# A graph layer's setup rearranged: node tiles among the edge groups, clearing on another engine, small sums and weight loads moved

## The chip, the cores and the metric

The kernel runs on one core of one Trainium2 chip. The metric is device time in microseconds (us), the median of three runs. Engine names follow the profile: PE is TensorE's matmul, PEld its weight load, DVE is VectorE, ACT ScalarE, POOL GpSimd, SP SyncE, which here only issues DMAs; a trailing q (SPq) is an engine's instruction queue.

## The reference

One message-passing layer over 3125 nodes of 256 features and 53125 edges, sorted by their first index, hidden width 512:

```python
h = jnp.maximum(_layernorm(x, axis=-1), 0.0)
msg_input = jnp.concatenate([h[i_idx], h[j_idx], edge_features], axis=-1)
messages = jax.nn.relu(msg_input @ mW1 + mb1) @ mW2 + mb2
aggregated = jax.ops.segment_sum(messages, i_idx, num_segments=N)
u = jax.nn.relu(jnp.concatenate([h, aggregated], axis=-1) @ uW1 + ub1)
return x + h + u @ uW2 + ub2
```

## The kernel before

All five engines run their own instruction streams, written out by hand; they are ordered only by semaphores (`wait_ge`, `then_inc`).

**Nodes** are cut into 25 tiles of 125 (`NT`, `NP`). The edges are sorted on the chip into blocks of 4 per node tile and written as records to DRAM, in 29 groups (`NG`, the last a third as long), and then taken 256 at a time as 240 pairs of half tiles (`NPAIR`).

**Stage 1, up to 156.8 us.** SP loads indices, x tiles and weights. PE multiplies the message's second matrix with the update's first (`upd_dram`, stored by ACT). DVE computes from the source indices how many edges each group has in each tile (`cells_b`, done at 31.3 us), then waits for PE's column sums of them (`cells_summed`, L1075 to L1079), and works out positions with long scans (L821) and additions (L825, L828). Beside it run 14 node tiles (`FRONT`). A node tile t is `slot(t)` on DVE (scales of t+2, statistics of t+4, which needs the x tile in SBUF), `node_part(t)` on ACT (root for t+4, normalised h of t+2, copies of PE's results, stores of B and U), `node_part(t)` on PE (transposes of t+1, then B, U and A by three groups of fp32 matmuls), `node_part(t)` on POOL (x+h, L456) and `low_A(t-1)` (L461, the lower half of A, needs ACT's copies of A), and `turn_over(t)` on SP (load of x tile t+5 once the sum of tile t-1 is stored, then the store of this tile's sum). Six x tiles are in flight (`XR`).

The ends of the record area must be zero. SP fills its tail with one DMA of 2112 KB (L367, `tail_zeroed`). When DVE knows the last pair of each node tile (`last_pair_set`), SP zeroes 13 of them and POOL 12, each in a loop (`zero_last_pairs`, L329 to L334), both standing behind tile 2 of stage 1. DVE and POOL wait for all 25 before the groups (L469 to L471, L875 to L877), because the source of the zeros lies under the one-hots, and the scatters follow.

**Stage 2, to 408.4 us.** For each group s, DVE makes up to 15 one-hots (L889) and the masked payload (L901), PE sorts by matmul (L1070, 60 matmuls), ACT stages the result (`stage_bank`), DVE finishes it (`finish_stage`) two groups later, and POOL scatters it (L485, 4 indirect DMAs). The other 11 node tiles stand in the odd groups 1 to 21 by `tile_after`. The accumulator S shares its memory with all of this; it is cleared in three parts at the end (`S_zeroed`): ACT (L622) and DVE (L924) clear the two halves of the one-hots, POOL the rest (L482), ahead of its scatters of group 27.

**Stage 3, to 1149.6 us.** Per pair: record load (SP), two gathers of B rows (POOL, L499), one-hots (DVE), transposes and matmuls with A (PE, L1111, L1113), the addition of the gathered rows (DVE, L955), relu in high and low parts (ACT, DVE), sums into S (PE, DVE).

**Stage 4.** SP loads the update weights (`w_upd`, 1 MB, over `w_in`) and the output weights (`w_out`, 0.5 MB, over `w_node`), then per tile U, x+h and counts. Per tile: DVE copies the sums (L977), PE transposes them (L1163), ACT copies, PE multiplies (L1180), DVE adds U (L1000), ACT applies relu (L666), PE multiplies with `w_out` (L1171), DVE adds and ACT stores. PE waits for both weight loads together (`upd_loaded` at 32) before its first transpose.

Of the kernel before, what the change touches and what calls it, by code (L numbers as in the profile page):

```python
# [6 lines left out]
def gnn_layer_kernel(nc, x, src, dst, edge_attr, mW1, mb1, mW2, mb2, uW1, ub1, uW2, ub2, out):  # L7
# [50 lines left out]
    def tile_after(s):  # L58
        t = FRONT + (s - 1) // 2
        return t if s % 2 == 1 and t < NT else None  # L60
# [9 lines left out]
    with ctx:  # L70
# [119 lines left out]
        x_t = x_more + [carve(NP, D), x_ring[0:NP, 0, :]]  # L190
# [79 lines left out]
        upd_loaded = sem("upd_loaded")  # L270
# [58 lines left out]
        def zero_last_pairs(eng, share, first, last):  # L329
            eng.wait_ge(last_pair_set, 1)  # L330
            eng.wait_ge(tail_zeroed, 16)
            with eng.Fori(first, last) as i:
                k = eng.value_load(last_pair[0:1, ds(i, 1)], min_val=0, max_val=NPAIR + NT - 1)
                eng.dma_start(pair_v[ds(k, 1), :, :].rearrange("j p w -> p (j w)"), zero).then_inc(zeroed[share], 16)  # L334

        @block.sync
        def _(sp):
# [72 lines left out]
            over_pairs(sp, load_records)  # L410
# [7 lines left out]
            sp.dma_start(w_out, uW2.rearrange("(k p) h -> p k h", p=128)).then_inc(upd_loaded, 16)  # L418
# [21 lines left out]
        def _(pool):  # L440
# [22 lines left out]
            for t in range(FRONT):  # L463
# [3 lines left out]
                if t == 2:  # L467
                    zero_last_pairs(pool, 1, ZSP, NT)
# [3 lines left out]
            for s in range(NG):  # L472
# [33 lines left out]
        def _(act):  # L506
# [177 lines left out]
        def _(dve):  # L684
# [222 lines left out]
            for s in range(NG):  # L907
# [11 lines left out]
            dve.wait_ge(masked_set, NG)  # L919
# [90 lines left out]
        def _(pe):  # L1010
# [20 lines left out]
            pe.wait_ge(w_loaded, 16 * (3 + KH))  # L1031
            pe.wait_ge(we_placed, 16 * (NSLOT + 3))
# [182 lines left out]
```

## Time and profile before

| | us |
|---|---|
| median of 3 runs (lowest, highest) | 1314.34 (1313.89, 1315.07) |
| the profiled execution, its own time | 1314.22 |
| its span, first to last instruction | 1312.6 |
| PE, DVE busy | 1202.7, 1086.1 |
| ACT, POOL busy | 718.1, 703.0 |
| mean granted clock of TensorE | 0.973 |

Busy time counts an engine as busy from the start of an instruction to its end. A wait is the idle time of an engine in front of an instruction, put down to the semaphore that came last. The granted clock is 1.00 for 2.4 GHz and 0.50 for 1.2 GHz.

### The profile page before, as it was taken

The numbers are of one execution on the slowest core, as the hardware profiler recorded it, in microseconds if no ns is written. First come the engines' busy times: TensorE is split into PE (matmuls) and PEld (weight loads), VectorE is DVE, ScalarE is ACT, GpSimd is POOL, SyncE is SP. The second block draws the span as 40 slices with busy tenths as digits, with TensorE's granted clock in tenths as the row PEclk, the third lists the DMA queues.
The fourth block names the chain that finished last, engine by engine and source line by source line (L and its number), as shares of the span: only waits on it lengthen the run. The fifth ranks groups of instructions, "written<-read, shape, count | busy, mean of one in ns | idle before, by whom it ended". The sixth has DMA issues, their size and how long they took to land.

```text
span 1312.6 us, 29704 instructions
## 1 busy us (share of the span) xinstructions
PE 1202.7 (92%) x6818; PEld 803.5 (61%) x6879; DVE 1086.1 (83%) x1959; ACT 718.1 (55%) x2101; POOL 703.0 (54%) x671
## 2 busy tenths in 40 slices
PE   4558999999974999999999999999999999969998
PEld 2225588888872555555555555555555555469997
DVE  7768899999984989989999989989899898824553
ACT  1134455555544666666666666666666666512232
POOL 0136367777777766666666666666666666300000
PEclk9779999999997999999999999999999999979999
DMA  7133433333324766667666676766766668765300
GB/s 215 53 94 113 116 107 123 122 124 117 121 85 133 213 194 195 193 193 197 196 194 194 191 199 196 195 193 190 201 195 193 196 195 172 146 184 166 96 21 27
DMA packets 120587, 204.97 MB, mean 156 GB/s; under 512 B 20381, under 2 KB 80788, under 8 KB 120538
## 3 DMA queue, kind: packets, MB, share of 16 engines
q0 software_dynamic: 44256, 142.09, 38.2%
q1 hardware_dynamic: 65606, 45.22, 12.4%
q10 hardware_dynamic: 10676, 17.05, 4.3%
q8 instruction: 26, 0.43, 0.2%
q14 instruction: 23, 0.19, 0.0%
HBM read 164.63 MB, written 39.52 MB: 156 GB/s over the span
## 4 chain that ended last, share of the span: by engine, by line
PE 71%; DVE 12%; DMA 6%; issue 5%; POOL 3%; ACT 1%; POOLq 1%; SPq 1%; DVEq 0%; ACTq 0%
PE ps L1111 16%; PE ps L1122 13%; PE ps L1070 8%; PE ps L1180 7%; PE ps L1113 7%; PE ps L1128 4%; DVE S L889 4%; PE ps L1126 4%; PE ps L1171 3%; PE ps L1100 3%; PE ps L1102 2%; PE ps L1048 1%; PE ps L1054 1%; PE ps L1058 1%; DMA mid<-B_dram,w_node 1%
## 5 line engine op out<-in xcount | busy, mean ns | idle before, releaser
L1111 PE MATMUL ps<-A,selT 125*128 x960 | 379.7, 477 | 3.1 <-ACT x_ring L631 1.0
L955 DVE TENSOR_TENSOR mid<-ps,mid 128x1024 f32<-128x1024 f32 x240 | 293.9, 1225 | 75.4 <-PE ps L1113 64.1
L499 POOL DMA_INDIRECT mid<-B_dram,w_node x240 | 232.2, 967 | 136.7 <-DVE hid_lo L962 92.8
L499 POOL DMA_INDIRECT mid<-B_dram,rec x240 | 233.7, 974 | 127.0 <-DVE hid_lo L962 76.4
L640 ACT ACTIVATE hid_hi<-mid 128x512 fp32r<-128x512 f32 x240 | 151.6, 632 | 231.0 <-DVE mid L955 231.0
L1122 PE MATMUL ps<-hid,sel 128*125 128x512 f32 x480 | 244.9, 591 | 0.0
L1111 PEld LDWEIGHTS ps<-A,selT 125*128 125x128 f32 x960 | 161.8, 191 | 128.5 <-issue 119.4
L485 POOL DMA_INDIRECT records<-mid,block_row x114 | 156.3, 1371 | 61.5 <-DVE mid L882 32.3
L1070 PE MATMUL ps<-tiles,S 125*128 125x208 bf16 x1690 | 155.3, 253 | 11.4 <-issue 8.7
L1113 PE MATMUL ps<-w_edge,eT 128*128 128x512 bf16 x420 | 164.7, 392 | 0.0
L947 DVE TENSOR_TENSOR S<-S,ps 125x512 f32 x240 | 163.1, 680 | 1.8 <-PE ps L1122 1.8
L962 DVE SCALAR_TENSOR_TENSOR hid_lo<-mid,hid_hi 128x512 fp32r<-128x512 f32 x240 | 164.0, 683 | 0.6 <-ACT hid_hi L640 0.4
L1070 PEld LDWEIGHTS ps<-tiles,S 125*128 125x128 bf16 x1690 | 149.1, 98 | 17.4 <-issue 17.3
L889 DVE TENSOR_SCALAR S<-iotaq,S 125x512 bf16<-125x512 f16 (+1 forms) x425 | 150.7, 425 | 0.1
L641 ACT ACTIVATE hid<-mid 128x512 f32<-128x512 f32 x240 | 147.6, 615 | 0.0
L1126 PE MATMUL ps<-hid_hi,sel 128*125 128x512 f32 x240 | 139.7, 582 | 0.9 <-ACT hid_hi L640 0.9
L1113 PEld LDWEIGHTS ps<-w_edge,eT 128*128 128x128 bf16 x480 | 46.8, 98 | 131.2 <-issue 131.2
L638 ACT CAST sel<-selb 128x256 fp32r<-128x256 bf16 x240 | 102.4, 427 | 0.0
L1122 PEld LDWEIGHTS ps<-hid,sel 128*125 128x125 f32 x480 | 89.1, 186 | 20.2
L1180 PEld LDWEIGHTS ps<-mid,w_in 128*128 128x128 f32 x800 | 96.0, 197 | 3.3 <-ACT mid L653 2.0
L1180 PE MATMUL ps<-mid,w_in 128*128 128x125 f32 x800 | 96.4, 280 | 1.4 <-ACT mid L653 1.4
L1128 PE MATMUL ps<-hid_lo,sel 128*125 128x512 f32 x240 | 95.4, 398 | 1.5 <-DVE hid_lo L962 1.2
(201 smaller groups left out, 1683.4 us busy)
## 6 DMA issues: line engine op xcount, KB each, us to landing
rec<-records SPq DMA_DIRECT2D x120, 66.0 KB
w_node<-records SPq DMA_DIRECT2D x120, 66.0 KB
B_dram<-rec ACTq DMA_DIRECT2D x25, 250.0 KB
U_dram<-selb ACTq DMA_DIRECT2D x25, 250.0 KB
late<-U_dram SPq DMA_DIRECT2D x25, 250.0 KB
mid<-B_dram,rec POOLq DMA_INDIRECT x240, 3.8
mid<-B_dram,w_node POOLq DMA_INDIRECT x240, 3.8
mid<-in_edge_attr_dram SPq DMA_DIRECT2D x28, 117.2 KB
```

The lines of the kernel that those rows point to most:

```text
L485: gp.indirect_dma_start(records[:, :], bass.IndirectOffsetOnAxis(ap=block_row[:, s, k:k + 1], axis=0), staged[:, s % 2, k, :], None).then_ ...
L499: nc.gpsimd.indirect_dma_start(g[:, s % RING, u, :], None, B_dram[:, :], bass.IndirectOffsetOnAxis(ap=rec_i[s][:, u, 0:1], axis=0)).then_i ...
L889: last = v.tensor_scalar(onehot[:, r, k, 0:128 * SETS[s]], iotaq[0:NP, 0:128 * SETS[s]], q_f[:, GC * s + k:GC * s + k + 1], None, ALU.is_e ...
L947: v.tensor_tensor(row, row, S_ps[s % 2], ALU.add).then_inc(S_added, 1)
L955: v.tensor_tensor(g[:, s % RING, :, :], z_ps[s % 2], g[:, s % RING, :, :], ALU.add).then_inc(z_summed, 1)
L962: v.scalar_tensor_tensor(hid_lo[:, s % 2, :], g[:, s % RING, 1, :], 0.0, hid_hi[:, s % 2, :].bitcast(f32), ALU.max, ALU.subtract).then_inc ...
L1070: last = mm(o, onehot[:, r, i, k * 128:(k + 1) * 128], masked[:, r, i, :], start=i == 0, stop=i == c - 1)
L1111: mm(z_ps[b][:, u, :], selT[0:NP, b, u, :], A[:, ds(k, 1), n, :].rearrange("p t h -> p (t h)"), start=n == 0, stop=False)
L1113: last = mm(z_ps[b][:, u, :], eT[:, b, u, :], w_edge[:, :], start=False, stop=True)
L1122: mm(S_ps[b], sel[:, b, 0, 0:NP].bitcast(f32), hid[:, b, :], start=False, stop=True).then_inc(pair_done, 1)
L1126: mm(S_ps[b], sel[:, b, 1, 0:NP], hid_hi[:, b, :], start=True, stop=False)
L1180: last = mm(ps[:, 3, c * NP:(c + 1) * NP], w_upd[:, k, c * 128:(c + 1) * 128], ST[:, k, 0:NP], start=k == 0, stop=k == KH - 1)
```

## The change

1. `tile_after` spreads tiles 14 to 24 over all 29 groups: behind groups 1, 4, 7, 10, 12, 15, 18, 20, 23, 26 and 28.
2. POOL's clearing of S goes to DVE, behind the last group and ahead of the last two `finish_stage`.
3. PE's sums of the cells stand ahead of its wait for the weights.
4. The zeroings of last pairs stand two per tile on SP and one per tile on POOL, from tile 2 on; the large zeroing of the tail stands behind the small weights.
5. The update weights are loaded behind the first eight record loads; the output weights have a semaphore of their own, for which PE waits only at the first output.
6. The x tiles take their six places in another order, and ACT's first copies for the pairs wait for less.

```diff
     def tile_after(s):
-        t = FRONT + (s - 1) // 2
-        return t if s % 2 == 1 and t < NT else None
+        for t in range(FRONT, NT):
+            if s == NG - 1 - (NT - 1 - t) * (NG - 2) // (NT - 1 - FRONT):
+                return t
+        return None
...
-        x_t = x_more + [carve(NP, D), x_ring[0:NP, 0, :]]
+        x_t = [carve(NP, D), x_ring[0:NP, 0, :]] + x_more
...
-        def zero_last_pairs(eng, share, first, last):
-            eng.wait_ge(last_pair_set, 1)
-            eng.wait_ge(tail_zeroed, 16)
-            with eng.Fori(first, last) as i:
-                k = eng.value_load(last_pair[0:1, ds(i, 1)], min_val=0, max_val=NPAIR + NT - 1)
-                eng.dma_start(pair_v[ds(k, 1), :, :].rearrange("j p w -> p (j w)"), zero).then_inc(zeroed[share], 16)
+        def zero_last_pair(eng, share, i):
+            k = eng.value_load(last_pair[0:1, i:i + 1], min_val=0, max_val=NPAIR + NT - 1)
+            eng.dma_start(pair_v[ds(k, 1), :, :].rearrange("j p w -> p (j w)"), zero).then_inc(zeroed[share], 16)
...
             for s in range(3):
                 load_edges(s)
-            sp.wait_ge(zero_set, 1)
-            sp.dma_start(pair_v[MIN_PAIRS:NPAIR, :, :].rearrange("j p w -> p j w"), ...
...
                 sp.dma_start(bias3[k:k + 1, :], we_b[k][DE:DE + 1, :]).then_inc(we_placed, 16)
+            sp.wait_ge(zero_set, 1)
+            sp.dma_start(pair_v[MIN_PAIRS:NPAIR, :, :].rearrange("j p w -> p j w"), ...
...
             for t in range(FRONT):
                 turn_over(t)
                 if t == 2:
-                    zero_last_pairs(sp, 0, 0, ZSP)
+                    sp.wait_ge(last_pair_set, 1)
+                    sp.wait_ge(tail_zeroed, 16)
+                if t >= 2:
+                    for i in range(2 * (t - 2), min(2 * (t - 1), ZSP)):
+                        zero_last_pair(sp, 0, i)
...
-            over_pairs(sp, load_records)
-            sp.wait_ge(cnt_set, 1)
-            sp.dma_start(cnt_dram[:, :], cnt_sb).then_inc(cnt_stored, 16)
+            for j in range(LOADS):
+                load_records(j, j, 0)
+            sp.wait_ge(A_set, NT)
+            sp.wait_ge(B_set, NT)
             for b in range(2):
                 sp.wait_ge(upd_stored[b], 16 * (KH // 2))
             sp.dma_start(w_upd[:, :, :], upd_dram.rearrange("k p h -> p k h")).then_inc(upd_loaded, 16)
+            over_later_pairs(sp, load_records)
+            sp.wait_ge(cnt_set, 1)
+            sp.dma_start(cnt_dram[:, :], cnt_sb).then_inc(cnt_stored, 16)
             sp.wait_ge(transposed, NPAIR)
-            sp.dma_start(w_out, ...).then_inc(upd_loaded, 16)
+            sp.dma_start(w_out, ...).then_inc(out_loaded, 16)
...
                 if t >= 1:
                     low_A(t - 1)
                 if t == 2:
-                    zero_last_pairs(pool, 1, ZSP, NT)
+                    pool.wait_ge(last_pair_set, 1)
+                    pool.wait_ge(tail_zeroed, 16)
+                if t >= 2 and ZSP + t - 2 < NT:
+                    zero_last_pair(pool, 1, ZSP + t - 2)
...
-                if s == NG - 2:
-                    pool.wait_ge(masked_set, NG)
-                    pool.wait_ge(onehot_set, NG)
-                    for r in range(2):
-                        pool.wait_ge(xh_stored[r], 16 * (NT // 2 + 1 - r))
-                    gp.memset(S_flat[:, 2 * Q0:], 0.0).then_inc(S_zeroed, 1)
...
+            for r in range(2):
+                act.wait_ge(xh_stored[r], 16 * ((NT - 1) // 2))
+            evacuate(0, 0)
             act.wait_ge(B_stored, 16 * NT)
             act.wait_ge(U_stored, 16 * NT)
-            for r in range(2):
-                act.wait_ge(xh_stored[r], 16 * (NT // 2 + 1 - r))
-            evacuate(0, 0)
+            act.wait_ge(xh_stored[0], 16 * (NT // 2 + 1))
             over_pairs(act, pair)
...
+            dve.wait_ge(masked_set, NG)
+            for r in range(2):
+                dve.wait_ge(xh_stored[r], 16 * ((NT - 1) // 2))
+            v.memset(S_flat[:, 2 * Q0:], 0.0).then_inc(S_zeroed, 1)
             finish_stage(NG - 2)
             finish_stage(NG - 1)
...
             pe.wait_ge(q_set, 1)
-            pe.wait_ge(w_loaded, 16 * (3 + KH))
-            pe.wait_ge(we_placed, 16 * (NSLOT + 3))
+            pe.wait_ge(cells_set, 1)
+            mm(ps[:, 4, 0:C0], onesb[0:NP, :], cells_b[:, 0:C0], start=True, stop=True)
...
-            pe.wait_ge(cells_set, 1)
-            mm(ps[:, 4, 0:C0], onesb[0:NP, :], cells_b[:, 0:C0], start=True, stop=True)
...
+            pe.wait_ge(w_loaded, 16 * (3 + KH))
+            pe.wait_ge(we_placed, 16 * (NSLOT + 3))
             transpose_h(0)
...
-            pe.wait_ge(upd_loaded, 32)
+            pe.wait_ge(upd_loaded, 16)
...
             def output(t, r):
+                if isinstance(t, int) and t == 0:
+                    pe.wait_ge(out_loaded, 16)
```

PE's four waits for B, A, its lower half and U also move behind the transposes of the first pair.

## Rows read from the trace of the kernel before

**Rows 1.** Waits, whole span: engine and line, releaser: us in total, times, longest.

```profile
DVE stat L697 <- DMA S<-in_x_dram: 20.2, 5, 8.8
DVE S L779 <- PE ps L1079: 7.4, 1, 7.4
```

**Rows 2.** Timeline of stage 1: start us, duration us, engine, line, instruction, idle before it.

```profile
42.87 0.57 PE L1076 MATMUL ps<-mid,onesb 125*128 125x493 bf16 x1 [14.56 <-DMA bias<-S]
...
88.11 0.43 DVE L697 BATCH_NORM_STATS2 stat<-S 125x6 f32<-125x256 f32 x1 [4.74 <-DMA S<-in_x_dram]
...
139.92 0.43 DVE L697 BATCH_NORM_STATS2 stat<-S 125x6 f32<-125x256 f32 x1 [5.43 <-DMA S<-in_x_dram]
```

**Rows 3.** Timeline of SP's queue in stage 1.

```profile
19.93 10.80 SPq L371 DMA_DIRECT2D ub_cols<-in_L_gnn_ub_dram  x1
...
63.24 21.18 SPq L334 DMA_DIRECT2D records<-S  x13
...
96.44 0.27 SPq L340 DMA_DIRECT2D S<-in_x_dram  x1
```

**Rows 4.** Groups by line: busy us, mean ns, then idle us before them.

```profile
L334 POOL DMA_DIRECT2D records<-S x12 | 6.7, 557 | 12.1 <-issue 12.1
```

**Rows 5.** Windows: us, busy PE, PEld, DVE, ACT, POOL, clock, DMA share, GB/s.

```profile
188.00:389.50 201.50, 191.47 (x1732) 164.17 (x1733) 198.84 (x518) 105.94 (x357) 157.75 (x119) 1.00 0.36 118
408.40:416.10 7.70, 4.00 (x15) 2.60 (x16) 1.22 (x3) 1.73 (x7) 4.03 (x4) 0.51 0.57 147
```

**Rows 6.** Timeline of the start of stage 4.

```profile
1150.12 0.43 DVE L977 COPY mid<-S 125x512 f32<-125x512 f32 x1
...
1150.72 0.50 SPq L418 DMA_DIRECT2D w_node<-in_L_gnn_uW_dram  x1
...
1159.02 1.09 PE L1163 MATMUL ps<-ident,mid 125*128 125x125 f32 x4 [9.44 <-DMA w_node<-in_L_gnn_uW_dram]
...
1160.84 6.70 PE L1180 MATMUL ps<-mid,w_in 128*128 128x125 f32 x32 [0.73 <-ACT mid L653]
...
1161.35 0.42 DVE L991 TENSOR_TENSOR late<-late 125x256 f32<-125x256 f32 x1 [0.70 <-DMA late<-cnt_dram]
...
1168.63 3.83 PE L1180 MATMUL ps<-mid,w_in 128*128 128x125 f32 x32 [0.67 <-ACT mid L653]
```

**Rows 7.** Chain that ended last: start us, us, what (tile 14 between two groups).

```profile
188.24 5.51 PE ps L1070 x60
...
199.54 5.46 PE ps L1070 x60
```

**Rows 8.** Timeline of DVE and POOL in a group with a tile.

```profile
213.27 3.39 DVE L889 TENSOR_SCALAR S<-iotaq,S 125x512 bf16<-125x512 f16 x4
...
214.21 0.81 POOL L456 TENSOR_TENSOR hid<-hid 125x256 f32<-125x256 f32 x1
214.99 1.25 POOL L461 TENSOR_TENSOR A<-A 125x512 fp32r<-125x512 f32 x1
```

**Rows 9.** Timeline at the start of the groups.

```profile
156.81 4.02 DVE L889 TENSOR_SCALAR S<-iotaq,S 125x512 bf16<-125x512 f16 x15
...
160.13 1.82 POOL L461 TENSOR_TENSOR A<-A 125x512 fp32r<-125x512 f32 x1 [4.67 <-ACT A L559]
```

**Rows 10.** DMA issues: KB each, median us from issue to landing.

```profile
records<-S SPq DMA_DIRECT2D x1, 2112.0 KB, 16.2
...
records<-S POOLq DMA_DIRECT2D x12, 66.0 KB, 2.0
```

**Rows 11.** Timeline at the end of the groups.

```profile
387.43 6.40 PE L1070 MATMUL ps<-tiles,S 125*128 125x208 bf16 x70 [1.54 <-issue]
...
393.25 4.38 POOL L482 MEMSET S<- 128x5120 f32 x1
...
397.57 3.26 DVE L924 MEMSET S<- 128x3840 f32 x1 [1.28 <-issue]
...
399.07 0.96 POOL L485 DMA_INDIRECT records<-mid,block_row  x1 [0.30 <-issue]
```

More of the change, by code:

```diff
@@ L268, in gnn_layer_kernel @@
                                                          sem("pair_done"), sem("S_added"))
-        upd_loaded = sem("upd_loaded")
+        upd_loaded, out_loaded = sem("upd_loaded"), sem("out_loaded")
         late_loaded = [sem(f"late_loaded{b}") for b in range(2)]
@@ L308, in over_pairs, with over_later_pairs @@
                 step(j, j, 0)
+            over_later_pairs(eng, step)
+        def over_later_pairs(eng, step):
             with eng.Fori(0, (NPAIR - 2 * LOADS) // UNROLL) as i:
@@ L365, in _ @@
                 load_edges(s)
-            sp.wait_ge(zero_set, 1)
-            sp.dma_start(pair_v[MIN_PAIRS:NPAIR, :, :].rearrange("j p w -> p j w"),
-                         zero.rearrange("p (o w) -> p o w", o=1).to_broadcast([128, NPAIR - MIN_PAIRS, 2 * REC])
-                         ).then_inc(tail_zeroed, 16)
             for c in range(KH):
@@ L378, in _ @@
                 sp.dma_start(bias3[k:k + 1, :], we_b[k][DE:DE + 1, :]).then_inc(we_placed, 16)
+            sp.wait_ge(zero_set, 1)
+            sp.dma_start(pair_v[MIN_PAIRS:NPAIR, :, :].rearrange("j p w -> p j w"),
+                         zero.rearrange("p (o w) -> p o w", o=1).to_broadcast([128, NPAIR - MIN_PAIRS, 2 * REC])
+                         ).then_inc(tail_zeroed, 16)
             def turn_over(t):
@@ L416, in _ @@
             sp.dma_start(w_upd[:, :, :], upd_dram.rearrange("k p h -> p k h")).then_inc(upd_loaded, 16)
+            over_later_pairs(sp, load_records)
+            sp.wait_ge(cnt_set, 1)
+            sp.dma_start(cnt_dram[:, :], cnt_sb).then_inc(cnt_stored, 16)
             sp.wait_ge(transposed, NPAIR)
-            sp.dma_start(w_out, uW2.rearrange("(k p) h -> p k h", p=128)).then_inc(upd_loaded, 16)
+            sp.dma_start(w_out, uW2.rearrange("(k p) h -> p k h", p=128)).then_inc(out_loaded, 16)
             sp.wait_ge(z_done, NPAIR)
@@ L918, in _ @@
             dve.wait_ge(we_placed, 16 * (NSLOT + 3))
-            dve.wait_ge(masked_set, NG)
             dve.wait_ge(tail_zeroed, 16)
@@ L1030, in _ @@
             pe.wait_ge(q_set, 1)
-            pe.wait_ge(w_loaded, 16 * (3 + KH))
-            pe.wait_ge(we_placed, 16 * (NSLOT + 3))
+            pe.wait_ge(cells_set, 1)
+            mm(ps[:, 4, 0:C0], onesb[0:NP, :], cells_b[:, 0:C0], start=True, stop=True)
+            mm(ps[:, 6, 0:C1], onesb[0:NP, :], cells_b[:, C0:], start=True, stop=True)
+            mm(ps[0:NP, 6, 256:256 + C1], before, cells_b[:, C0:], start=True, stop=True)
+            mm(ps[0:NP, 7, 0:C0], before, cells_b[:, 0:C0], start=True, stop=True).then_inc(cells_summed, 1)
             def transpose_h(t):
@@ L1073, in group @@
                         last.then_inc(sets_done, 1)
-            pe.wait_ge(cells_set, 1)
-            mm(ps[:, 4, 0:C0], onesb[0:NP, :], cells_b[:, 0:C0], start=True, stop=True)
-            mm(ps[:, 6, 0:C1], onesb[0:NP, :], cells_b[:, C0:], start=True, stop=True)
-            mm(ps[0:NP, 6, 256:256 + C1], before, cells_b[:, C0:], start=True, stop=True)
-            mm(ps[0:NP, 7, 0:C0], before, cells_b[:, 0:C0], start=True, stop=True).then_inc(cells_summed, 1)
+            pe.wait_ge(w_loaded, 16 * (3 + KH))
+            pe.wait_ge(we_placed, 16 * (NSLOT + 3))
             transpose_h(0)
@@ L1089, in _ @@
                     node_part(tile_after(s))
-            pe.wait_ge(order_done, 1)
-            pe.wait_ge(B_set, NT)
-            pe.wait_ge(A_set, NT)
-            pe.wait_ge(A_lo_set, NT)
-            pe.wait_ge(U_set, NT)
             def transposes(j, s):
@@ L1139, in pair @@
                     sums(j - 1, (s - 1) % LOADS, 0)
+            pe.wait_ge(order_done, 1)
             transposes(0, 0)
+            pe.wait_ge(B_set, NT)
+            pe.wait_ge(U_set, NT)
+            pe.wait_ge(A_set, NT)
+            pe.wait_ge(A_lo_set, NT)
             over_pairs(pe, pair)
```

## The prediction

> **What bounds the kernel now.** I read the profile in the order of its stages: the table of windows, the list of waits, the timeline at each border between stages, then the chain that ended last. The profiled execution took 1314.22 us, its span 1312.6 us; the median of the runs is 1314.34 us. The sum is made against 1314.22 and moved by the 0.1 us between them.
>
> There are four stages. Up to 156.8 us VectorE works out the order of the edges, and 14 node tiles run beside it. From 156.8 us come the 29 groups of edges with the other 11 tiles. The 240 pairs run from 408.4 us to about 1149.6 us, TensorE busy nearly throughout; the change touches only their start. Then come the 25 output tiles.
>
> In the first stage VectorE's own order of work sets the pace, and it stands still in three places: 7.4 us for the sums of the cells [rows 1], because TensorE makes them only at 42.87 us, when the last small weight has landed [rows 2]; the wait ends at 44.3, so it began at 36.8. And it waits 20.2 us, five times, for x tiles [rows 1]: 4.7 us for tile 8 and 5.4 us for tile 15 [rows 2], and the longest, 8.8 us, for tile 9. The first two have one cause: SyncE issues its 13 zeroings of last pairs in one piece from 63.2 to 84.4 us, the load of x 8 comes right behind, that of x 9 at 96.4 us [rows 3], because GpSimd, held by its own 12 [rows 4], added tile 3 only then.
>
> In the stage of the groups VectorE is busy 198.8 of 201.5 us and TensorE 191.5 [rows 5]: both are full, VectorE is the fuller. At the end TensorE waits 9.4 us for weights [rows 6].
>
> **Part 1: cells summed early.** VectorE reaches its wait at 36.8 us. TensorE is free for the sums from about 32.2 us on (ScalarE's copy of `q_upd`), and needs 1.4 us for four matmuls (42.87 to 44.24), or about as much at a low clock. So VectorE goes on at 36.9 in place of 44.3 us: **-7.4 us**, all of it on VectorE's chain. TensorE's first tile still waits for the weights; its later ones wait for VectorE, so the cover holds.
>
> **Part 2: zeroings spread over the tiles.** Each SyncE zeroing costs 21.18/13 = 1.63 us [rows 3] and each of GpSimd (6.7+12.1)/12 = 1.57 us [rows 4]. Two per tile on SyncE are 3.3 us, inside a tile's time of 5.8 us on TensorE (193.75 to 199.54 in the chain [rows 7]); one per tile on GpSimd fits too, beside its two additions (0.81 and 1.25 us [rows 8]). So x tiles 8 and 9 are asked for one tile apart, at about 65 and 72 us (tile 2 stored at 62, two zeroings 3.3; then tile 3's addition and store), and wanted at 76.0 and 81.6 (VectorE reached its waits for them at 83.4 and 93.7, less 7.4, the second less 4.7 as well): **-4.7 and -8.8 us**. The wait for tile 15 stays: it comes from VectorE's long operations on the order, behind which tiles queue, and these move as a whole. Between nothing and 5.4 us of it could go; I take nothing.
>
> The price: the last GpSimd zeroing now stands behind tile 12's lower half of A (`low_A(12)`), and VectorE waits for all zeroings before group 0. In the trace VectorE starts group 0 at 156.81, while that addition starts only at 160.13, held till then by ScalarE's copy of A [rows 9]. Addition 1.27 (its length when VectorE is idle; 1.82 beside the one-hots), then 0.9 to get the zeroing out, then 2.0 to land [rows 10]: 160.13+1.27+0.9+2.0 = 164.3. VectorE stands from 156.8 to 164.3: **+7.5 us**. Behind it stands the whole stage of the groups. Bounds: 0, if the zeroing is early enough, and 9.
>
> **Part 3: the large zeroing moved.** 2112 KB land 16.2 us after issue [rows 10], and the next issue of SyncE hung 10.8 us behind it [rows 3]. Now this stands at 41.6 us, ahead of the first store of x. It lands at about 58 us; then come the load of x 6 (58.3, wanted at 64.1) and of x 7 (about 63, wanted at 69.7), each some 3 to 5.5 us long. It fits with 0 to 3 us to spare: **0**, bounds 0 and +5. The zeroings of last pairs need it at about 63: covered.
>
> **Part 4: tiles spread over the groups, tile 24 last.** The total of each engine stays. VectorE pays for a tile in its one-hots: four of them take 3.39 us (others 1.1 to 1.3) while GpSimd's additions run from 214.21 to 216.24 [rows 8]. Spreading moves this 2.1 us about and takes one of 11 out of the stream: -2.1 us. What it puts at the end: tile 23 (5.8 us) now stands between TensorE's groups 26 and 27. Group 26 ends at 385.9, less 2.1, tile 23 ends at 389.6, group 27 takes 5.5 [rows 7] and ends at 395.1, where it ended about 392.9 before (of 387.43 to 393.83, group 28 0.9) [rows 11]. ScalarE's staging adds 1.5: GpSimd can scatter group 27 from about 396.9.
>
> The Trainium skill ("SBUF — State Buffer", section "SBUF: two separate sides") has VectorE in a two-port mode and GpSimd lock each other out of a port for a whole instruction; the long one-hots agree. By that rule spreading gains nothing on VectorE but the tile taken out.
>
> **Part 5: S cleared by VectorE.** GpSimd's clearing took 4.38 us, and its scatters of group 27 began at 397.8. On VectorE the 5120 words cost 3.26x5120/3840 = 4.35 us [rows 11]. It begins when x 23 is stored: GpSimd's addition at about 386, store 5, so about 392, and it ends at about 396.3, within what VectorE waits for ScalarE anyway. If that cover went, up to 4.4 us would come in. Then four scatters of 1.27 (0.96 and 0.30 idle [rows 11]), the two additions of tile 24 (2.1), and two scatters: 396.9+5.1+2.1+2.5 = 406.6, against 406.8 before. Tile 24's A is in place at 403.0, ScalarE's zeroing (4.1) ends at 407.1, still ahead of the first records (408.4+1.8). Parts 4 and 5 together: **0**, bounds -3 and +5.
>
> **Part 6: the update weights loaded at the start of the pairs.** 1 MB goes out behind the first eight record loads, some 4 us after 408.4, while the first pairs wait for their gathers: 147 GB/s run there and VectorE adds its first pair at 416.1 [rows 5]. At that rate the load takes 7 us of transfer time beside them. Below: 0, if there is room; above: 7. Half the gathers of the first pair are out ahead of it, so I take **+2**. The pairs run at TensorE's pace and don't win it back.
>
> The Trainium skill ("DMA: Bandwidth & Descriptors", section "Issuing engines are not separate DMA queues") says transfers from all queues interleave on the same engines. By that rule the load is not free here, though issued by another queue than the gathers; the sum would be at +3 to +5 in place of +2.
>
> **Part 7: the end.** VectorE has the first sums at 1150.12+0.43 = 1150.55 [rows 6]. TensorE transposed them only at 1159.02, on the landing of the load of the output weights issued at 1150.72, after 1 MB of update weights. Now only the update weights are asked for, long there. Transposes 1.1, copy 0.6: tile 0's matmuls start at 1152.3 and take not 6.70 but about 3.8 us, as tile 1's did [rows 6]; TensorE had idled 9 us before the 6.70 and its granted clock was at 1.2 GHz (0.50), now it idles 1 us. End 1156.1. Late next are tile 0's U, x and counts: they landed at about 1161.3 behind 1.5 MB of weights; behind 0.5 MB, at the 187 GB/s of that stretch (2.06 MB in 11 us), about 1156.2. VectorE's 1.5 us on them and the addition (0.68) end at 1158.5; tile 1's matmuls start at 1158.6, before at 1168.63. The pace afterwards is TensorE's; the output weights (landed by 1155) are wanted only at 1162. **-10.0 us**, bounds -8 (if the clock stays low) and -11.5.
>
> **Sum:** -7.4-13.5+7.5+0+0+2-10.0 = **-21.4 us**; 1314.2-21.4 = 1292.8, with the 0.1 of the median **1293 us**.
>
> **Rivals.**
> (A) *The last zeroing is not late*: if GpSimd gets it out with its neighbours, 7.5 us are not lost: 1285.5. For: it is one DMA. Against: the order in the code and the row at 160.13.
> (B) *The moved bulk costs more*: x 6 and x 7 come late behind the 2112 KB (+5), or the 1 MB delays the first pairs by its full 7 (another +5): 1298 to 1303. For: SyncE hung 10.8 us behind it before.
> (C) *TensorE binds the groups*: the chain runs over TensorE from 188 to 342 us. If VectorE's share were only its 7.2 us a group and 1 us a tile, about 213 us, evenly spread tiles would shorten the 232.7 us of the stage by 20: 1273. Against: VectorE's busy time, 98.7%.
> (D) *Slower: the clock*. Now TensorE waits some 7 us before group 0 and rests a little in each group. If its granted clock fell to 1.2 GHz there, a group would take about 9.6 in place of 5.5 us (by the 6.70 for 3.83 us of two like tiles at the end [rows 6]), against VectorE's 7.2: +2.4 a group. From 9 such groups on the gain is gone; with all 29, +70: 1363. Against: the clock was 1.00 over the whole stage [rows 5].
>
> **How the numbers follow.** Forecast 0.62 (own range 1288 to 1298), A 0.13, B 0.16, C 0.05, D 0.04. Faster is all but D and a corner of B; within 0.2%, about what a measurement of this kernel can tell from no change, 0.01; slower 0.03. Range 1283 to 1303: it leaves out C, D and the tails, some 0.15.
>
> **What would show it.** Cell sums near 32 us and VectorE's order going on at 36.9; no wait for x 8 and 9; VectorE's wait of some 7 us before group 0, which then starts at about 143.4 in place of 156.8; the last scatter and the first load of records at about 395; a first addition of the pairs 8 to 12 us later; tile 1's matmuls 8 to 9 us after the last sums, not 19. I am wrong if group 0 starts later than 148 or before 138, or if the groups take less than 225 us.

## The result, and the profile after

The changed kernel took **1302.74 us** (median of 6 runs, 1299.64 to 1308.36), the kernel before 1314.70 in 6 runs beside them (1312.63 to 1315.16). The ratio is 0.9918, 95% interval 0.9895 to 0.9942: faster, by 12.0 us where 21.4 were forecast. Its profiled execution took 1301.61 us, its span 1299.9.

The span lost 12.7 us, and I read where by five places that each kernel passes: VectorE's first one-hots of group 0, the first record load, the tenth pair's product of `hid` with its one-hots on TensorE (called its `sums` below), VectorE's last addition into S, the end.

| us | before | after | difference | forecast |
|---|---|---|---|---|
| group 0 starts | 156.81 | 145.60 | -11.2 | -13.4 |
| group 0 to first record load | 251.6 | 251.5 | -0.1 | 0 |
| record load to tenth sums of the pairs | 37.9 | 42.3 | +4.4 | +2 |
| tenth sums to last addition into S | 703.1 | 704.8 | +1.7 | 0 |
| last addition to the end | 163.2 | 155.7 | -7.5 | -10.0 |
| sum | 1312.6 | 1299.9 | -12.7 | -21.4 |

Stage 1, timeline of the changed kernel (start us, duration us, engine, line, idle before it). L788 is VectorE's first use of the cells' sums, L898 the one-hots, L336 a zeroing, L472 the lower half of A, L555 ScalarE's copy of B:

```profile
32.63 0.62 PE L1047 MATMUL ps<-mid,S 125*125 125x493 bf16 x1
36.57 0.70 DVE L788 TENSOR_SCALAR S<-ps 128x493 f32<-128x493 f32 x1
42.11 5.71 SPq L388 DMA_DIRECT2D xh_dram<-hid  x1
76.28 0.41 DVE L706 BATCH_NORM_STATS2 stat<-S 125x6 f32<-125x256 f32 x1
134.49 0.43 DVE L706 BATCH_NORM_STATS2 stat<-S 125x6 f32<-125x256 f32 x1 [0.95 <-DMA S<-in_x_dram]
138.08 0.59 ACT L555 COPY rec<-ps 125x512 f32<-125x512 f32 x1 [3.41 <-DMA B_dram<-rec]
141.21 1.27 POOL L472 TENSOR_TENSOR A<-A 125x512 fp32r<-125x512 f32 x1 [4.37 <-ACT A L567]
143.62 0.54 POOL L336 DMA_DIRECT2D records<-S  x1 [1.14 <-issue]
145.60 4.03 DVE L898 TENSOR_SCALAR S<-iotaq,S 125x512 bf16<-125x512 f16 x15 [10.40 <-DMA records<-S]
```

Against [rows 1 to 3]: the wait for the cells is gone, tile 8 (76.28) is there without one, the issue behind the 2112 KB hung 5.7 us and delayed no x tile. Then VectorE is done at 135.2 us and stands still for 10.4, until the last zeroing has come, which GpSimd issued behind the addition held by ScalarE, the row that answers to [rows 9]. ScalarE for its part had waited 3.4 us for the store of an earlier B before it could copy that tile's B (138.08), which it did not at that tile in the kernel before. TensorE idles behind it, and its first group is long:

```profile
144.20 0.42 PE L1074 MATMUL ps<-bias,onesb 3*125 3x512 bf16 x1
152.13 8.12 PE L1085 MATMUL ps<-tiles,S 125*128 125x208 bf16 x59 [7.32 <-DVE tiles L910]
```

The start of the pairs (L423 loads the update weights, L967 adds gathered rows):

```profile
397.10 1.78 SPq L415 DMA_DIRECT2D rec<-records  x4
400.94 0.38 SPq L423 DMA_DIRECT2D w_in<-upd_dram  x1
407.75 1.22 DVE L967 TENSOR_TENSOR mid<-ps,mid 128x1024 f32<-128x1024 f32 x1 [7.32 <-DMA mid<-B_dram,rec]
411.00 1.91 PE L1129 MATMUL ps<-hid,sel 128*125 128x512 f32 x2
415.14 1.23 DVE L967 TENSOR_TENSOR mid<-ps,mid 128x1024 f32<-128x1024 f32 x1 [0.79 <-PE ps L1120]
415.31 1.02 PE L1129 MATMUL ps<-hid,sel 128*125 128x512 f32 x2
```

The same windows as [rows 5], from the first record load (us, busy PE, PEld, DVE, ACT, POOL, clock, DMA share, GB/s):

```profile
397.10:404.80 7.70, 4.09 (x15) 2.48 (x16) 1.19 (x3) 1.73 (x7) 3.84 (x4) 0.50 0.69 183
397.10:416.00 18.90, 12.88 (x43) 7.04 (x43) 7.13 (x11) 5.94 (x19) 11.35 (x12) 0.65 0.76 232
```

The kernel before has, in the longer window and in its first pairs (L955 adds gathered rows, L1122 is `sums`):

```profile
416.14 1.22 DVE L955 TENSOR_TENSOR mid<-ps,mid 128x1024 f32<-128x1024 f32 x1 [4.44 <-DMA mid<-B_dram,rec]
419.14 1.02 PE L1122 MATMUL ps<-hid,sel 128*125 128x512 f32 x2
421.98 1.23 DVE L955 TENSOR_TENSOR mid<-ps,mid 128x1024 f32<-128x1024 f32 x1
408.40:427.30 18.90, 14.48 (x63) 8.29 (x65) 11.21 (x18) 8.86 (x27) 12.62 (x13) 0.80 0.67 188
```

The first addition came 10.65 us behind the record load in place of 7.75, the third 18.0 in place of 13.6, the granted clock over the first 18.9 us was 0.65 in place of 0.80, and TensorE issued 43 matmuls in place of 63. From the fourth pair on both kernels keep 3.0 us a pair: what was lost stays lost.

The end, answering to [rows 6] (L989 copies sums, L1175 transposes, L1194 multiplies, L1003 needs tile 0's counts, L1012 adds U):

```profile
1144.96 0.43 DVE L989 COPY mid<-S 125x512 f32<-125x512 f32 x1
1145.10 0.38 SPq L429 DMA_DIRECT2D w_node<-in_L_gnn_uW_dram  x1
1145.54 0.62 PE L1175 MATMUL ps<-ident,mid 125*128 125x125 f32 x4 [1.11 <-DVE mid L989]
1146.88 5.46 PE L1194 MATMUL ps<-mid,w_in 128*128 128x125 f32 x32 [0.72 <-ACT mid L662]
1151.49 0.43 DVE L989 COPY mid<-S 125x512 f32<-125x512 f32 x1 [6.10 <-DMA late<-in_L_gnn_ub_dram]
1153.69 0.42 DVE L1003 TENSOR_TENSOR late<-late 125x256 f32<-125x256 f32 x1 [1.77 <-DMA late<-cnt_dram]
1156.02 3.81 PE L1194 MATMUL ps<-mid,w_in 128*128 128x125 f32 x32 [3.25 <-DVE late L1012]
```

Tile 1's matmuls begin 11.1 us behind the start of the copy of the first sums, where it was 18.5.

### The profile page after: what moved, and what is told of

Its sections match the earlier page's. It is cut to its first block, busy times and chain, and to the rows that moved or that the text cites. A ratio compares the mean times of both kernels' runs of the same rounds, so it can differ in the third digit from the quotient of the medians.

```text
span 1299.9 us, 29686 instructions
## 1 busy us (share of the span) xinstructions
PE 1211.2 (93%) x6878; PEld 805.3 (62%) x6879; DVE 1089.7 (84%) x1960; ACT 718.3 (55%) x2101; POOL 701.0 (54%) x669
## 3 DMA queue, kind: packets, MB, share of 16 engines
q1 hardware_dynamic: 65606, 45.22, 12.7%
## 4 chain that ended last, share of the span: by engine, by line
PE 79%; issue 6%; DMA 5%; DVE 4%; POOL 4%; POOLq 1%; ACT 1%; SPq 0%; DVEq 0%; ACTq 0%
PE ps L1118 18%; PE ps L1129 15%; PE ps L1085 10%; PE ps L1120 8%; PE ps L1194 7%; PE ps L1135 4%; PE ps L1133 4%; PE ps L1185 3%; PE ps L1107 2%; PE ps L1109 2%; PE ps L1063 1%; PE ps L1069 1%; DMA mid<-B_dram,w_node 1%; PE ps L1073 1%; POOL S L467 1%
## 5 line engine op out<-in xcount | busy, mean ns | idle before, releaser
L967 DVE TENSOR_TENSOR mid<-ps,mid 128x1024 f32<-128x1024 f32 x240 | 293.8, 1224 | 80.6 <-PE ps L1120 64.9
L1129 PE MATMUL ps<-hid,sel 128*125 128x512 f32 x480 | 245.8, 593 | 0.0
L1120 PE MATMUL ps<-w_edge,eT 128*128 128x512 bf16 x480 | 188.8, 393 | 0.0
L1085 PE MATMUL ps<-tiles,S 125*128 125x208 bf16 x1690 | 159.4, 256 | 22.7 <-issue 13.1
L1085 PEld LDWEIGHTS ps<-tiles,S 125*128 125x128 bf16 x1690 | 152.3, 99 | 29.5 <-issue 28.3
L898 DVE TENSOR_SCALAR S<-iotaq,S 125x512 bf16<-125x512 f16 (+1 forms) x425 | 147.6, 417 | 12.9 <-DMA records<-S 10.4
L649 ACT ACTIVATE hid<-mid 128x512 f32<-128x512 f32 x240 | 147.6, 615 | 0.0
L1129 PEld LDWEIGHTS ps<-hid,sel 128*125 128x125 f32 x480 | 89.4, 186 | 20.1
L1194 PE MATMUL ps<-mid,w_in 128*128 128x125 f32 x800 | 95.1, 278 | 4.0 <-DVE late L1012 3.2
L1194 PEld LDWEIGHTS ps<-mid,w_in 128*128 128x128 f32 x800 | 94.7, 195 | 5.6 <-issue 3.4
```

The source lines that it names most:

```text
L967: v.tensor_tensor(g[:, s % RING, :, :], z_ps[s % 2], g[:, s % RING, :, :], ALU.add).then_inc(z_summed, 1)
L1085: last = mm(o, onehot[:, r, i, k * 128:(k + 1) * 128], masked[:, r, i, :], start=i == 0, stop=i == c - 1)
L1120: last = mm(z_ps[b][:, u, :], eT[:, b, u, :], w_edge[:, :], start=False, stop=True)
L1129: mm(S_ps[b], sel[:, b, 0, 0:NP].bitcast(f32), hid[:, b, :], start=False, stop=True).then_inc(pair_done, 1)
L1194: last = mm(ps[:, 3, c * NP:(c + 1) * NP], w_upd[:, k, c * 128:(c + 1) * 128], ST[:, k, 0:NP], start=k == 0, stop=k == KH - 1)
```

## The experiments

Each kernel ran beside the kernel before on the same chip; the ratio is to that. The five places of every profiled execution (us; "start" is record load to tenth sums, "pairs" from there to the last addition into S):

| kernel | group 0 (VectorE's wait for the last zeroing) | groups | start | pairs | end |
|---|---|---|---|---|---|
| before | 156.8 (none) | 251.6 | 37.9 | 703.1 | 163.2 |
| after | 145.6 (10.4) | 251.5 | 42.3 | 704.8 | 155.7 |
| after_again | 146.2 (7.2) | 251.0 | 43.4 | 703.3 | 157.7 |
| e1_weights_late | 149.1 (7.4) | 250.8 | 38.2 | 703.0 | 160.8 |
| e2_weights_middle | 147.8 (9.4) | 251.0 | 38.1 | 703.3 | 156.4 |
| e3_zeroings_two_a_tile | 137.9 (none) | 251.4 | 41.9 | 703.5 | 156.8 |
| e4_cells_alone | 149.6 (none) | 251.7 | 38.1 | 704.5 | 162.0 |
| e5_zeroings_alone | 150.3 (7.6) | 251.0 | 38.1 | 704.7 | 162.9 |
| e6_gpsimd_clears | 145.7 (8.5) | 252.9 | 43.4 | 704.6 | 157.0 |
| e7_old_spacing | 147.2 (7.1) | 248.8 | 43.3 | 704.8 | 156.2 |
| e8_tail_order | 147.5 (9.4) | 252.4 | 42.3 | 704.9 | 154.8 |
| e10_together | 140.3 (none) | 248.3 | 38.1 | 706.0 | 153.5 |
| e11_zeroing_ahead | 139.0 (none) | 253.1 | 42.0 | 705.5 | 157.2 |
| e12_weights_pair16 | 147.6 (9.7) | 251.2 | 38.1 | 705.7 | 154.9 |

"Pairs" moved between 703.0 and 706.0 us with no relation to the edits; the four that ran together, after_again to e3, agree better (703.0 to 703.5).

**The changed kernel again.**

> The changed kernel once more, unaltered, as the measure for the runs beside it. Its runs so far: median 1302.7 us, from 1299.6 to 1308.4. Expected: 1300 to 1306 us, faster than the kernel before by 9 to 14 us.

Measured: 1302.40 us (1298.18 to 1304.15), ratio 0.9906 (0.9887 to 0.9926). It is the measure for the experiments: 1302.4.

**The update weights' load.** Two kernels move the same block on SyncE:

```diff
# e1: back to the end                     # e2: half way through the pairs
-            (w_upd load)                 -            (w_upd load)
             over_later_pairs(...)        +            over_later_pairs(sp, load_records, 0, 14)
             (store of the counts)        +            (w_upd load)
+            (w_upd load)                 +            over_later_pairs(sp, load_records, 14)
```

> The changed kernel with one step put back: the 1 MB load of the update weights stands behind all record loads again, as in the kernel before; the output weights keep their own semaphore. Theory 1 (the early load holds up the first pairs): between the first record load and the steady pace of the pairs the changed kernel lost 4.4 us against the kernel before (third sums of the pairs 6.9 us early, record load 11.3 us early), and here they come back, so the steady pairs stand 11 us earlier than in the kernel before. At the end TensorE waits again some 5 us for 1 MB, and the U, x and counts of the first tiles land behind 1.5 MB, so the 7.4 us of the end are lost: 1302.7-4.4+7.4 = 1305.7 us. Theory 2 (the start of the pairs is slow for another reason, such as the new order of TensorE's and ScalarE's waits there): the pairs stay 6.9 us early, only the end is lost, 1310 us.

> The changed kernel with the same 1 MB load put in the middle of the pairs, behind the record load of pair 119. Theory 1 (it costs only where pairs are short of transfers, at the start): the 4.4 us come back and nothing is lost, since a pair in the middle has 0.3 of its transfer time free and its loads go out eight pairs ahead: 1298.3 us, with the steady pairs 11 us earlier than in the kernel before. Theory 2 (the start is slow for another reason): no change, 1302.7 us. Theory 3 (1 MB holds up whatever gathers it meets): the first pairs are quick, but VectorE or TensorE shows a gap of 3 to 5 us in the middle, and the time stays near 1302.

Measured: e1 1301.49 us (ratio 0.9907, 0.9886 to 0.9928), e2 1297.76 us (0.9869, 0.9847 to 0.9892). In both the start of the pairs is back at 38 us, as theory 1 has it and theory 2 does not. The additions of e2, whose first record load was at 398.82:

```profile
406.74 1.23 DVE L970 TENSOR_TENSOR mid<-ps,mid 128x1024 f32<-128x1024 f32 x1 [4.58 <-DMA mid<-B_dram,rec]
409.69 1.23 DVE L970 TENSOR_TENSOR mid<-ps,mid 128x1024 f32<-128x1024 f32 x1 [0.34 <-issue]
412.58 1.23 DVE L970 TENSOR_TENSOR mid<-ps,mid 128x1024 f32<-128x1024 f32 x1
```

In the middle the load costs nothing: from 750 to 790 us, just behind its issue at 745.85, VectorE's only wait in front of an addition is the usual one for TensorE, 14 times, 0.6 us at most. So theory 3 falls. e1 missed its size: 1305.7 was expected. With the load at the end that stage took 160.8 us, 4 longer than in the other kernels, not 7.4: TensorE now starts at the landing of the update weights alone, 6.7 us behind the first sums (before, with both weights, 8.5).

```profile
1142.10 0.38 SPq L427 DMA_DIRECT2D w_in<-upd_dram  x1
1148.99 1.10 PE L1175 MATMUL ps<-ident,mid 125*128 125x125 f32 x4 [7.68 <-DMA w_in<-upd_dram]
```

What part 6 takes at the start, 4 to 5 us, it gives at the end, 4 us: the 1 MB load as the change places it is worth nothing in the time. In the middle it gives both: 4.6 us by the times, whose intervals still touch, and 4 to 5 by the start of the pairs.

**Which pair is early enough.** As e2, with the load behind the record load of pair 15 (the two calls end and begin at 1 in place of 14).

> The changed kernel with the 1 MB load of the update weights behind the record load of pair 15 in place of that of pair 7 (the run in the middle had it behind pair 119). Theory 1 (it costs only beside the first pairs' gathers, for which everything waits, and TensorE drops to its low clock meanwhile): from the first record load to the tenth sums 38 us in place of 42 to 43, no gap of VectorE or TensorE over 1 us where it lands, 1297.8 us as with the load in the middle. Theory 2 (the pipeline needs some dozens of pairs to have its gathers ahead): a gap of 2 to 4 us moves with the load to pairs 8 to 12, and the time is 1300 to 1302 us.

Measured: 1299.66 us (0.9899, 0.9878 to 0.9919). The trace has theory 1: start 38.1 us, and from the issue at 429.6 us on TensorE was busy 14.85 of 15.4 us at full clock beside 268 GB/s. The time lies between both theories, and its interval holds both; I go by the trace.

```profile
398.75:406.45 7.70, 4.21 (x15) 2.60 (x16) 1.25 (x3) 1.73 (x7) 3.84 (x4) 0.50 0.60 157
429.60:445.00 15.40, 14.85 (x68) 8.17 (x66) 13.19 (x20) 9.67 (x30) 9.96 (x11) 1.00 0.82 268
```

**The last zeroing.**

```diff
# e3, on GpSimd
-                if t >= 2 and ZSP + t - 2 < NT:
-                    zero_last_pair(pool, 1, ZSP + t - 2)
+                if t >= 2:
+                    for i in range(ZSP + 2 * (t - 2), min(ZSP + 2 * (t - 1), NT)):
+                        zero_last_pair(pool, 1, i)
# e11, on GpSimd: low_A(t - 1) moved behind the zeroing, still one per tile
```

> The changed kernel with GpSimd's 12 zeroings two per tile, behind tiles 2 to 7, in place of one per tile behind tiles 2 to 13. Theory 1 (the last zeroing, late behind the lower half of A of tile 12, is what VectorE waits 10.4 us for): the wait before group 0 goes, group 0 starts at 135.2 in place of 145.6 us, TensorE goes from tile 13 into group 0 without its 7.3 us of idle time and at its full clock: 1302.7-10.4 = 1292.3 us. Theory 2 (TensorE takes over as what binds there, since it ends tile 13 only at 144.8 us): VectorE is early by 10 us, but group 0 on TensorE by 7.3 only, and the stage gives back a part: 1295 to 1297 us. Theory 3 (two zeroings a tile hold GpSimd's additions, and with them the loads of x): VectorE waits for x tiles 8 to 12 again, 3 to 6 us, 1296 to 1299 us.

> The changed kernel with GpSimd's zeroing still one per tile, but ahead of the lower half of A of the tile before, in place of behind it. Theory 1 (what was late is the place in GpSimd's queue, behind an addition that waits for ScalarE's copy of A, not the number of zeroings): at tile 13 the zeroing goes out behind x+h (136.1 to 136.8 us) instead of behind the lower half of A (141.2 to 142.5), so it lands near 140.5 and VectorE starts group 0 some 5 to 7 us earlier than in the changed kernel (145.6 to 149.1 in its profiles), at 140 to 142: 1302.4-6 = 1296.5 us, between the changed kernel and the run with two zeroings a tile (1292.3). Theory 2 (spreading to tile 13 itself is too late, or the transfer waits behind others): group 0 at 145 or later, 1301 to 1303 us.

Measured: e3 1292.33 us (0.9837, 0.9818 to 0.9856), e11 1297.19 us (0.9869, 0.9845 to 0.9893). In e3 the last zeroing goes out at 101.8 us and nothing stops VectorE just in front of group 0, which starts at 137.9 and not at 135.2, since VectorE had waited 6.1 us for two x tiles at 116 to 122; TensorE passes from tile 13 to group 0 without a pause:

```profile
101.76 0.54 POOL L336 DMA_DIRECT2D records<-S  x1 [0.98 <-issue]
137.26 0.42 DVE L707 BATCH_NORM_STATS2 stat<-S 125x6 f32<-125x256 f32 x1
137.88 2.45 DVE L899 TENSOR_SCALAR S<-iotaq,S 125x512 bf16<-125x512 f16 x9
146.22 0.26 PE L1097 MATMUL ps<-mid,onesb 24*1 24x240 bf16 x1
146.41 5.75 PE L1086 MATMUL ps<-tiles,S 125*128 125x208 bf16 x62
```

Theory 1 of both holds. In e11 the zeroing, at 135.3 us, stands one addition earlier in GpSimd's queue and the wait is gone as well:

```profile
135.27 0.54 POOL L336 DMA_DIRECT2D records<-S  x1
142.32 1.82 POOL L472 TENSOR_TENSOR A<-A 125x512 fp32r<-125x512 f32 x1 [6.50 <-ACT A L567]
```

So the place in the queue decided, behind an addition that waits for ScalarE, and not the number of zeroings per tile. VectorE began 138.99, 1.1 us behind e3; that e11's groups took 253.1 us is not explained.

**Parts 1 and 2 alone,** on the kernel before: e4 has only the four matmuls ahead of the wait for the weights, e5 only the zeroings spread and the 2112 KB moved.

> The kernel before with part 1 alone: TensorE sums the cells ahead of its wait for the weights. Theory 1 (what VectorE gains there it keeps): VectorE passes the sums at 36.9 in place of 44.3 us and starts group 0 at 149.4 in place of 156.8: 1314.0-7.4 = 1306.6 us. Theory 2 (x tiles 8 and 9 come when the zeroings let them, not when VectorE asks, so that its waits for them grow by what it is earlier): group 0 starts at 154 to 157 us, 1311 to 1314 us, and part 1 gives its gain only together with part 2.

> The kernel before with parts 2 and 3 alone: the zeroings of last pairs two per tile on SyncE and one per tile on GpSimd, the 2112 KB behind the small weights. Theory 1 (terms add up): 13.5 us of waits for x tiles 8 and 9 go, 7 to 10 us of waiting for the last zeroing come: 1314.0-13.5+8.5 = 1309 us, group 0 at about 152 us. Theory 2 (the last zeroing comes at the pace of the node tiles, which does not hang on the sums of the cells): group 0 starts at 146 to 149 us as in the changed kernel, 1304 us, VectorE waits only 1 to 4 us for the zeroing, and in the changed kernel part 1 only made that wait longer.

Measured: e4 1305.49 us (0.9926, 0.9912 to 0.994), e5 1309.79 us (0.9968, 0.9956 to 0.998). Theory 1 of both: group 0 at 149.6 (-7.2) and 150.3 us (-6.5), VectorE of e5 waiting as the sum had it:

```profile
150.34 4.03 DVE L894 TENSOR_SCALAR S<-iotaq,S 125x512 bf16<-125x512 f16 x15 [7.56 <-DMA records<-S]
```

Together that would put group 0 at 143.1 us, the forecast's 143.4. The eight profiles that have both parts and the wait show 145.6 to 149.1, mean 147.1. So some 4 us go where the two meet: against e5, part 1 brings VectorE to the wait only 4.3 us earlier (138.5 in the mean of the eight, 142.8 in e5) and the last zeroing only some 3, in place of 7.4, a part of what theory 2 of e5 said. And the wait for tile 15 or 16 that [rows 2] shows (5.4 us) is there in most of these profiles (3.7 to 5.8 us in five of the eight, 1 to 3 in three), and absent in e5.

**Parts 4 and 5, one by one.** e6 puts GpSimd's clearing back, e7 the old `tile_after` (ScalarE and VectorE then wait for the stores of all 25 tiles).

> The changed kernel with part 5 put back: GpSimd clears the rest of S ahead of its scatters of group 27. Theory 1 (in the new order of tiles GpSimd has the room): its last scatter of group 26 ends at 381.4, tile 23's sum is stored by then, it clears until 385.9, and its scatters of group 27 began at 386.0 in the changed kernel: 0 to +1 us, 1302.4 to 1303.4. Theory 2 (the clearing on VectorE is what pays for tiles at the end): the first record load comes 4.4 us later, 1306.8 us.

> The changed kernel with part 4 put back: tiles 14 to 24 behind the odd groups 1 to 21, VectorE still clears the rest of S (it and ScalarE wait for the stores of all 25 tiles). Theory 1 (parts 4 and 5 cancel: the new spacing costs what the clearing on VectorE gains): in the kernel before, GpSimd's clearing ended at 397.6 while VectorE had the rows of group 27 at 394.5; so from the start of group 0 to the first record load it is 3 us shorter than the 251 of the changed kernel, 248: 1299.4 us. Theory 2 (spreading is worth something by itself, tiles no longer crowding the first groups): the time grows by 2 to 5 us, 1305 to 1307. Theory 3 (neither matters): 1302.4.

Measured: e6 1304.68 us (0.9922, 0.9909 to 0.9936), e7 1299.70 us (0.9877, 0.9862 to 0.9892). The groups took 252.9 and 248.8 us, against 251.2 in the changed kernel's two profiles. Without an edit there this stage took 250.8 to 253.1 us in eight profiles. So the new spacing costs some 2.4 us (e7's theory 1; e10 has 248.3 with the old spacing too, and both lie below all eight), while what the clearing on VectorE gains in the new order, 1.7 us, cannot be told from e6's theory 1, nothing to 1; theory 2 falls. In e6 GpSimd clears ahead of its scatters of group 27:

```profile
382.82 4.39 POOL L496 MEMSET S<- 128x5120 f32 x1
387.37 0.97 POOL L499 DMA_INDIRECT records<-mid,block_row  x1 [0.17 <-DVE mid L897]
```

**The loads at the end.**

```diff
+            (waits: z_done, x+h and U stored; ub2 load; tile 0: U and x loads)
+            sp.wait_ge(z_summed, NPAIR)
+            (w_out load)
             sp.wait_ge(cnt_set, 1)
             (store of the counts, wait for it)
-            (w_out load; ub2 load; tile 0: U and x loads)
             (tile 0: counts load; tile 1 ...)
```

> The changed kernel with another order of SyncE's loads at the end: the row of ub2 and tile 0's U and x go out once TensorE has done the last pair's products with A (they stood behind the store of the counts), the output weights behind VectorE's last addition of gathered rows, then the store of the counts and the loads of counts. The change's tail gained 5.5 to 7.5 us of the 10 forecast. Theory 1 (tile 1 waited for tile 0's counts, U and x, which landed 8 us behind the output weights, not for TensorE): tile 0's counts land at some 4 us behind the last sums in place of 8.7, the second tile's matmuls begin when the first tile's end, 3 to 5 us earlier, and the stretch from the last addition into S to the end is 152 to 154 us in place of 156.7: 1298.5 us. Theory 2 (the low clock of TensorE, 5.5 us for a tile's 32 matmuls, and not the loads, took the rest of the forecast): at most 1 us, 1301.5 us. Theory 3 (loads that go out beside the last pairs' gathers hold these up): last addition 1 to 3 us later, 1302 to 1303 us.

Measured: 1301.56 us (0.9893, 0.9875 to 0.9912), the end 154.8 us, where the changed kernel's two profiles have 155.7 and 157.7: some 2 us less than their mean, of the 3 to 5 of theory 1. The time is the one of theory 2, but the times are too close to tell. The counts go out last and still land last:

```profile
1147.68 0.29 SPq L444 DMA_DIRECT2D cnt_dram<-iota  x1
1147.91 0.43 DVE L990 COPY mid<-S 125x512 f32<-125x512 f32 x1
1150.48 0.35 SPq L446 DMA_DIRECT2D late<-cnt_dram  x1
1154.09 0.42 DVE L1004 TENSOR_TENSOR late<-late 125x256 f32<-125x256 f32 x1 [4.46 <-DMA late<-cnt_dram]
1156.42 5.43 PE L1195 MATMUL ps<-mid,w_in 128*128 128x125 f32 x32 [2.33 <-DVE late L1013]
```

Store of 12 KB 2.8 us, load of tile 0's counts (62.5 KB) 3.6 us: this way through DRAM, begun when the last counts are there, is what remains. Theory 2 has a share of its own: in each of the ten profiles in which the update weights are there before the end, one of the first two tiles took 5.4 to 6.3 us for its 32 matmuls and the other 3.8. Where it is tile 0 (after, e10, e12) this lies beside the wait for the counts and costs nothing, the end took 153.5 to 155.7 us; where it is tile 1, as here, 154.8 to 157.7.

**Together.** e3, e2, e7 and e8 at once, and VectorE's clearing behind its last two `finish_stage`.

> All that helped at once, on the changed kernel: GpSimd's zeroings two per tile, the update weights loaded in the middle of the pairs, tiles 14 to 24 behind the odd groups 1 to 21, VectorE's clearing of S moved behind both of its last finishes of groups (it stood ahead of them and ended at 385.1 us while the rows of group 27 were wanted from some 384), and the order of loads at the end as in the run beside it. Theory 1 (the places are independent, each on the chain): 1302.4-10.1-4.6-2.7-1-3.9 = 1280 us, with group 0 at 137 to 138 us, 248 us of groups, 38 us to the tenth sums, tail 152 to 154. Theory 2 (with VectorE early, TensorE or the records bind the groups, and part of the 13.8 us of the first three is lost): 1284 to 1288 us.

Measured: **1287.90 us** (1285.44 to 1291.56), ratio 0.9801 (0.9783 to 0.9819), 27 us under the kernel before and 14.5 under the changed one. It is under both. Theory 2's time, though not by its mechanism: groups (248.3), start (38.1) and end (153.5) are where theory 1 had them, group 0 is at 140.3, behind 1.6 and 5.0 us of waits for x tiles, and the pairs took 706.0.

## Why the prediction was wrong

The direction held, and each part did what it was meant to do; the gain was forecast nearly twice too large. Three terms were mis-sized, all to the same side: those of the last zeroing, of the early load and of the end.

- **Part 1, -7.4:** right, -7.2 alone (e4); beside part 2 it is worth less, which the next two points take in.
- **Part 2, -4.7 and -8.8 of waits:** right, both are gone; **+7.5 for the last zeroing:** the failed step. It was worked out by letting `low_A(12)`, and with it the zeroing, move with VectorE by all that VectorE gained, from 160.1 to 139.2 us. It came at 141.2 in the profiled execution and at 141.9 in the mean of the eight. ScalarE held it: in the profiled execution by the 3.4 us that it waited for a store of B, in others by waits of up to 9.3 us (e1) for VectorE's statistics of a later tile; no run takes these apart. VectorE waited 7.1 to 10.4 us, mean 8.6; the bound of 9 was too low.
- **A term at nothing in part 2.** VectorE reached that wait at 135.2 us in the profiled execution, but at 138.5 in the mean of the eight, where the sum has 135.9. The wait for x tile 15 or 16 is not the reason: VectorE's waits for x tiles were 4.1 us in the mean, against 5.4 in the sum, and "I take nothing" was fair. VectorE's own instructions before group 0 took longer: 122.5 us in the profiled execution and 123.4 in the mean, 119.8 before. Of this the five long scans have 1.3 to 2.1 us. The cause was not tested (the last section has what the rows show). Together the two put group 0 at 145.6, or 147.1 in the mean, not 143.4: a miss of 2.2 us in the profiled execution, 3.7 in the mean.
- **Part 3, 0:** right.
- **Parts 4 and 5, 0:** right as a sum. The new spacing costs 2.4 us (e7), and the clearing on VectorE would gain about that much with the old one, where GpSimd's stood in front of its scatters; e10 and e7 have both the old spacing and VectorE's clearing. Of the 4.3 us of VectorE's clearing, from 381.3 us on, all but 1.1 lay where VectorE waits for ScalarE anyway; the sum had all of it there.
- **Part 6, +2:** mis-sized, +4.4 here, +4.0 to +5.5 in the seven profiles that have it. The transfer's own share was near: the first addition came 2.9 us later behind the record load. What was left out, another 1.5 us up to the third addition, is what follows from it, the clock being at least a part: TensorE, kept waiting by it, had a granted clock of 0.65 from 12 to 16 us behind the record load, where the kernel before had 1.00 (1.2 GHz is 0.50), and the first `sums` took 1.91 us (L1129), not 1.02. I had that price in rival D and did not ask for it here. The rule of the Trainium skill ("DMA: Bandwidth & Descriptors", section "Issuing engines are not separate DMA queues"), by which all queues share the engines, gave +3 to +5, and the trace agrees: 183 GB/s in place of 147 in the first 7.7 us, and a later gather.
- **Part 7, -10.0:** mis-sized, -7.5 here, -5.5 to -8.3 in the seven other profiles with the same order of loads at the end and the update weights there. "They landed ... about 1156.2" priced tile 0's inputs by bytes alone, 5.7 us behind the first sums. They were there 8.3 behind. SyncE asks for them only when the counts are stored, for the counts themselves 1.9 us behind the first sums, and this load took 6.4 us beside the output weights and the inputs of tiles 0 and 1; in e8, with most of these ahead of it, 3.6. And the 3.8 us of matmuls did not hold for both tiles: 5.46 on tile 0 here, 5.4 to 6.3 on tile 1 in seven others.
- **Rivals:** A falls (e3 made it true and gained 10.1 us, not 7.5). B's second half, the 1 MB in front of the first pairs, came true at 4.0 to 5.5 of its 7; its first half (x 6 and 7) did not. C and D fall: the groups took 251.5 us, at a granted clock of 0.99 but for the first, 8.12 us behind TensorE's idle 7.3.

The 1.7 us more in the steady pairs belong to no part: without any edit there the same stretch varied by 3.

## What to carry to other kernels

A wait removed is worth what the next one leaves: follow the instruction that will end last through every queue that it stands in, and put what others wait for ahead of what itself waits. A large load "hidden" in the start of a pipeline can cost there, since everything waits for the first small transfers, and TensorE's lower clock adds to it: 4.0 to 5.5 us here, where the same load behind pair 15 or 119 held up nothing. Price a chain through DRAM by its landings, store and load, not by its bytes.

## What was not expected of the hardware

GpSimd's x+h takes 0.7 us by itself and took up to 4.4 beside VectorE's scans of 2125 elements (L830), ending 0.5 us behind the scan:

```profile
71.89 4.44 POOL L467 TENSOR_TENSOR S<-S,hid 125x256 f32<-125x256 f32 x1
```

```profile
70.64 5.18 DVE L830 TENSOR_TENSOR_SCAN run_t<-hot_t 125x2125 f16<-125x2125 f16 x1
75.85 0.16 DVE L714 RECIPROCAL stat<-stat 125x1 f32<-125x1 f32 x1
```

VectorE pays too, when GpSimd was first. The scan of 5.18 us began while GpSimd's lower half of A ran; the scan before it, which began ahead of the addition beside it, took 4.55:

```profile
65.08 4.55 DVE L830 TENSOR_TENSOR_SCAN run_t<-hot_t 125x2125 f16<-125x2125 f16 x1
66.54 3.62 POOL L467 TENSOR_TENSOR S<-S,hid 125x256 f32<-125x256 f32 x1
70.11 1.27 POOL L472 TENSOR_TENSOR A<-A 125x512 fp32r<-125x512 f32 x1
```

The scan at 76.82 us is like the one at 70.64. In the kernel before GpSimd issued its 12 zeroings from 72.6 to 90.8 us, no scan began inside an addition, and all five took 4.55 to 4.58. So spreading the zeroings puts GpSimd's additions beside VectorE's scans. This fits the longer VectorE work of the account above, but no run shows how much of it comes from there. Nor is one zeroing per tile one per fixed time: in the changed kernel GpSimd's twelve went out 5.5 to 9.3 us apart. And an issue on SyncE hung 5.7 us behind the 2112 KB in the new place, 10.8 in the old.
